# A three-stage kernel: values stored as two bf16 parts by the first stage, four pairs of the last stage loaded during the attention, and four table subtractions moved to GpSimd

### Which function is being tuned?

```
x: (2, 8, 256, 512)                        # batch, channels, features, width; all float32
n = group_norm(x, 4 groups)
q, k, v = conv1x7(Wq n + bq), ...          # per channel a 256x256 product, then a convolution along the width
q, k = rope(q), rope(k)                    # 8 heads of 32 features
a = softmax(q k^T / sqrt(256)); o = a v    # 16 units (batch x channel), each 8 heads of 512 x 512
x = x + mix1x1(Wo o + bo)                  # mixes the 8 channels
n = group_norm(x, 4 groups)
out = x + sphere_conv3x3(n) + bias         # bilinear taps that depend on the row
```

### What was edited?

In `front`, the values leave PSUM as a bf16 high part (ScalarE, as before) and a bf16 low part (a new subtraction on DVE for each of the 40 windows); V in DRAM holds both, in as many bytes. ScalarE presets the accumulator of q and k ahead of that of the values. In `attend`, the values are loaded in two parts into three buffers, and the two splitting operations of each unit are gone. After unit 13 its queue loads the first four pairs of `blend` (Z and x) into the space of q0 and k0. In `blend`, the four table subtractions go from DVE to GpSimd, `make` starts one pair later (`MAKE_FROM` 3 for 2), and ScalarE's table with the square root is loaded at the start. The four subtractions leave the DVE block, and PE and DVE take pairs 0 to 3 from `pair_tiles`.

```diff
 # front
+            def v_low(m):
+                v.wait_ge(v_high, m + 1)
+                nc.vector.tensor_tensor(vout[m % 2][:, :, 1], acc_v[0:VR], vout[m % 2][:, :, 0], ALU.subtract).then_inc(v_kept, 1)
...
                 if n < TOTAL and norm_slot(n):
                     x_low(*norm_slot(n))
+                if n:
+                    v_low(n - 1)
...
-                nc.scalar.activation(vout[m % 2][:], acc_v[0:VR], ACT.Copy).then_inc(v_kept, 1)
+                nc.scalar.activation(vout[m % 2][:, :, 0], acc_v[0:VR], ACT.Copy).then_inc(v_high, 1)
...
                 if n < TOTAL:
+                    place_qk(n)
                     place_v(n)
-                    place_qk(n)
 # attend
-        v = [sb(f"a_v{s}", [P, QT, F]) for s in range(2)]
-        vh = [sb(f"a_vh{s}", [P, QT, F], BF16) for s in range(2)]
-        vl = [sb(f"a_vl{s}", [P, QT, F], BF16) for s in range(2)]
+        VALUES = 3
+        v = [sb(f"a_v{s}", [P, QT, 2, F], BF16) for s in range(VALUES)]
+        vh, vl = ([t[:, :, part] for t in v] for part in range(2))
...
+            half = UNITS - CHANNELS
+            sp.wait_ge(col_full, STEPS * half)
+            for j in range(FH):
+                sp.wait_ge(z_stored[j], 16 * half)
+            for g in range(AHEAD):
+                zz, xx = pair_tiles(spaces, g)
+                load_mixed(sp, Z, zz, 0, g, ahead_in[g])
+                load_two(sp, T["x"], xx, 0, g, ahead_in[g])
...
-            def v_high(n):
-                act.wait_ge(v_in[n % 2], 16 * (n // 2 + 1))
-                if n >= 2:
-                    act.wait_ge(mixed, SETS * (n - 1))
-                nc.scalar.activation(vh[n % 2][:], v[n % 2][:], ACT.Copy).then_inc(v_hi, 1)
...
-            def v_low(n):
-                pool.wait_ge(v_hi, n + 1)
-                nc.gpsimd.tensor_tensor(vl[n % 2][:], v[n % 2][:], vh[n % 2][:], ALU.subtract).then_inc(v_lo, 1)
...
 # blend
-        MAKE_FROM = 2
+        MAKE_FROM = 3
...
-            for g in range(PAIRS + U):
+            for g in range(AHEAD, PAIRS + U):
                 load_pair(g)
...
+            pool.wait_ge(hi_ready, 1)
+            nc.gpsimd.tensor_tensor(side_hl[1][0:KS], side[0:KS], side_hl[0][0:KS], ALU.subtract).then_inc(lo_ready, 1)
+            pool.wait_ge(lo_ready, 1)
+            pool.wait_ge(hi_ready, 2)
+            nc.gpsimd.tensor_tensor(centre_hl[P // 2:], centre[P // 2:], centre_hl[P // 2:], ALU.subtract).then_inc(lo_ready, 1)
+            pool.wait_ge(lo_ready, 2)
+            pool.wait_ge(hi_ready, 3)
+            nc.gpsimd.tensor_tensor(l_side_hl[1][0:KS], l_side[0:KS], l_side_hl[0][0:KS], ALU.subtract).then_inc(lo_ready, 1)
+            pool.wait_ge(lo_ready, 3)
+            pool.wait_ge(hi_ready, 4)
+            nc.gpsimd.tensor_tensor(l_centre_hl[1][:], l_centre[:], l_centre_hl[0][:], ALU.subtract).then_inc(lo_ready, 1)
...
+            act.preload_act_table_set("sqrt_and_others")
             nc.scalar.activation(side_hl[0][0:KS], side[0:KS], ACT.Copy).then_inc(hi_ready, 1)
 # new helpers; AHEAD = 4
+def pair_tiles(spaces, g):
+    held = spaces[g // 2][:].bitcast(FP32)
+    return (held[:, (2 * (g % 2) + a) * 2 * W:(2 * (g % 2) + a + 1) * 2 * W].rearrange("p (t w) -> p t w", t=2) for a in range(2))
```

More of the change, by code:

```diff
@@ L195, in load_row_part, with load_two, load_mixed @@
     sp.dma_start(tile[rows, heads].rearrange("d h t o w -> d h (t o w)"), src[:, heads]).then_inc(landed, 16)
+AHEAD = 4
+def pair_tiles(spaces, g):
+    held = spaces[g // 2][:].bitcast(FP32)
+    return (held[:, (2 * (g % 2) + a) * 2 * W:(2 * (g % 2) + a + 1) * 2 * W].rearrange("p (t w) -> p t w", t=2) for a in range(2))
+def load_two(sp, src, to, b, n, landed):
+    for t in range(2):
+        sp.dma_start(to[:, t, :], src[b, :, (2 * n + t) * KR:(2 * n + t + 1) * KR].rearrange("c h w -> h c w")).then_inc(landed, 16)
+def load_mixed(sp, Z, to, b, n, landed):
+    sp.dma_start(to, Z[b, n * 2 * KR:(n + 1) * 2 * KR].rearrange("(t h) c w -> (h c) t w", t=2)).then_inc(landed, 16)
 def load_rows(sp, QK, tile, a, i, s, part, landed):
@@ L238, in front @@
         turned = sb("f_turned", [P, 2, 2 * C, OW])
-        vout = [sb(f"f_vout{s}", [VR, 2, F]) for s in range(2)]
+        vout = [sb(f"f_vout{s}", [VR, 2, 2, F], BF16) for s in range(2)]
         bias = [sb(f"f_bias{half}", [P, QKV]) for half in range(HALVES)]
@@ L299, in front @@
         v_full = sem("f_v_full")
+        v_high = sem("f_v_high")
         v_kept = sem("f_v_kept")
@@ L407, in store_v @@
                             sp.dma_start(V[b, mh * QUAD + c, column(j) + skip:column(j) + OW],
-                                         vout[m % 2][c * OW + skip:(c + 1) * OW, mh, :]).then_inc(v_stored[m % 2], 16)
+                                         vout[m % 2][c * OW + skip:(c + 1) * OW, mh].rearrange("r a f -> r (a f)")).then_inc(v_stored[m % 2], 16)
                     else:
-                        sp.dma_start(V[b, mh * QUAD:(mh + 1) * QUAD, column(j):column(j) + OW], vout[m % 2][:, mh, :]).then_inc(v_stored[m % 2], 16)
+                        sp.dma_start(V[b, mh * QUAD:(mh + 1) * QUAD, column(j):column(j) + OW], vout[m % 2][:, mh].rearrange("r a f -> r (a f)")).then_inc(v_stored[m % 2], 16)
             def store_q(g):
@@ L878, in _, with attend @@
                     clear_pad(g)
-def attend(nc, T, QK, V, Z, mixing, q0, k0, qk0_in, negmax0):
+def attend(nc, T, QK, V, Z, mixing, spaces, q0, k0, qk0_in, negmax0, ahead_in):
     with ExitStack() as ctx:
@@ L939, in attend @@
         max_in = [sem(f"a_max_in{u}") for u in range(PAIR)]
-        v_in = [sem(f"a_v_in{s}") for s in range(2)]
+        v_in = [sem(f"a_v_in{s}") for s in range(VALUES)]
         wo_in = [sem(f"a_wo_in{s}") for s in range(CHANNELS)]
-        v_hi = sem("a_v_hi")
-        v_lo = sem("a_v_lo")
         row_full = sem("a_row_full")
@@ L1046, in load_v @@
             def load_v(n):
-                if n >= 2:
-                    sp.wait_ge(v_lo, n - 1)
-                sp.dma_start(v[n % 2][:], V[entry(n), channel(n)].rearrange("(t p) f -> p t f", p=P)).then_inc(v_in[n % 2], 16)
+                if n >= VALUES:
+                    sp.wait_ge(mixed, SETS * (n - VALUES + 1))
+                sp.dma_start(v[n % VALUES][:].rearrange("p t a f -> p t (a f)"), V[entry(n), channel(n)].rearrange("(t p) f -> p t f", p=P)
+                             ).then_inc(v_in[n % VALUES], 16)
             def load_wo(i, m):
@@ L1138, in mix_set @@
                 if g == 0:
-                    pe.wait_ge(v_lo, n + 1)
+                    pe.wait_ge(v_in[n % VALUES], 16 * (n // VALUES + 1))
                 if kt == 0 and quad:
@@ L1144, in mix_set @@
                         h = g // QT * QUAD + r
-                        last = nc.tensor.matmul(mix[r * DH:(r + 1) * DH, :], vv[n % 2][:, kt, h * DH:(h + 1) * DH], part[p][:, r, :],
+                        last = nc.tensor.matmul(mix[r * DH:(r + 1) * DH, :], vv[n % VALUES][:, kt, h * DH:(h + 1) * DH], part[p][:, r, :],
                                                 start=kt == j == 0, stop=kt == QT - 1 and j == 2)
@@ L1239, in store_z @@
                 act.dma_start(Z[entry(n), j * P:(j + 1) * P, channel(n)], z[j][:]).then_inc(z_stored[j], 16)
-            pipeline(quads(KEEP, log_weight) + units(TURN + 1, keep_max) + units(TURN + 2, load_max) + units(EXP - 2, v_high) + steps(EXP, exp) + quads(KEEP, invert)
+            pipeline(quads(KEEP, log_weight) + units(TURN + 1, keep_max) + units(TURN + 2, load_max) + steps(EXP, exp) + quads(KEEP, invert)
                      + tails(TAIL + QT, keep_out) + tails(TAIL + QT + 1, store_z))
@@ L1264, in low_part, with blend @@
                 nc.gpsimd.tensor_tensor(pl[p][:, r, :], prob[p][:, r, :], ph[p][:, r, :], ALU.subtract).then_inc(lo_pool, 1)
-            pipeline(units(EXP - 1, v_low) + lows(EXP + 1, low_part, True))
-def blend(nc, T, Z, X1, XP, out, mixing, spaces):
+            pipeline(lows(EXP + 1, low_part, True))
+def blend(nc, T, Z, X1, XP, out, mixing, spaces, ahead_in):
     with ExitStack() as ctx:
@@ L1407, in step_of_tile, with ring @@
             return next(first + tiles.index(t) for bb, _, _, _, _, tiles, _, first in SEQ if bb == b and tiles is not None and t in tiles)
+        first_pairs = [list(pair_tiles(spaces, g)) for g in range(AHEAD)]
+        def ring(g):
+            return (g - AHEAD) % U, (g - AHEAD) // U + 1
         LOADS = len(list(polar_loads()))
@@ L1419, in load_pair @@
             def load_pair(g):
-                b, n, s = g // PAIRS, g % PAIRS, g % U
-                if g >= U:
+                b, n, s = g // PAIRS, g % PAIRS, (g - AHEAD) % U
+                if g >= AHEAD + U:
                     sp.wait_ge(acc_full, 2 * (g - U) + 2)
-                sp.dma_start(z[s][:], Z[b, n * 2 * KR:(n + 1) * 2 * KR].rearrange("(t h) c w -> (h c) t w", t=2)).then_inc(z_in[s], 16)
-                if g >= U:
+                load_mixed(sp, Z, z[s][:], b, n, z_in[s])
+                if g >= AHEAD + U:
```

(31 more changed lines are left out.)

### What does the profiler show before the change?

One profiled execution on the slowest core, in us unless ns is written; L12 is line 12 of the kernel. 1 busy time (PEld: TensorE's weight loads), 2 busy tenths in 40 slices (PEclk: granted clock), 3 DMA queues, 4 the chain that ended last, 5 costly groups with the idle time before them and its releaser, 6 DMA issues. The chain is left out here.

```text
span 1190.4 us, 25545 instructions
## 1 busy us (share of the span) xinstructions
PE 1064.7 (89%) x10352; PEld 565.2 (47%) x10352; DVE 818.7 (69%) x1174; ACT 712.0 (60%) x1164; POOL 767.5 (64%) x782
## 2 busy tenths in 40 slices
PE   0899999999998989999888988999976789899997
PEld 0777777777761233333333333333322345454553
DVE  5888665555569978888888888888831974444344
ACT  3877767777653666666667666666674332346345
POOL 1144455555453988999988888999994019909900
PEclk9999999999995999999999999999998899899999
DMA  9944433433356764462717344551000999765761
GB/s 304 305 131 121 124 94 108 138 100 100 90 149 152 123 155 69 81 105 58 114 38 121 76 84 78 90 98 37 19 18 28 323 346 287 237 232 160 199 205 47
DMA packets 137765, 159.05 MB, mean 134 GB/s; under 512 B 17856, under 2 KB 85712, under 8 KB 137644
## 3 DMA queue, kind: packets, MB, share of 16 engines
q1 hardware_dynamic: 114544, 122.58, 42.1%
q10 hardware_dynamic: 14560, 25.66, 6.3%
q0 software_dynamic: 8544, 9.18, 2.9%
HBM read 106.54 MB, written 52.89 MB: 134 GB/s over the span
## 5 line engine op out<-in xcount | busy, mean ns | idle before, releaser
L1264 POOL TENSOR_TENSOR a_pl<-a_prob 128x512 bf16<-128x512 f32 x416 | 442.6, 1093 | 37.5 <-ACT a_prob L1217 37.0
L1217 ACT ACTIVATE a_prob<-a_col 128x512 f32<-128x512 f32 x512 | 288.7, 596 | 150.1 <-PE a_col L1122 143.3
L1170 DVE TENSOR_REDUCE a_negmax<-a_row 128x1 f32<-128x512 f32 x384 | 246.4, 681 | 55.3 <-PE a_row L1101 54.4
L501 PE MATMUL f_acc<-f_wh,f_xhl 128*32 128x384 bf16 x2560 | 163.5, 327 | 0.0
L619 DVE TENSOR_TENSOR f_yl<-f_acc,f_yh 128x768 bf16<-128x768 f32 x80 | 76.3, 956 | 88.5 <-ACT f_yh L727 88.5
L1181 DVE TENSOR_TENSOR a_pl<-a_prob 128x512 bf16<-128x512 f32 x96 | 115.8, 1207 | 20.6 <-ACT a_prob L1217 20.6
L850 POOL TENSOR_TENSOR f_straight<-f_straight,f_turned 128x832 f32<-128x832 f32 x40 | 85.5, 2137 | 65.6 <-DVE f_turned L645 65.6
L1122 PE MATMUL a_col<-a_q,a_k 98*128 98x512 bf16 x256 | 97.8, 389 | 30.7 <-ACT a_prob L1217 26.9
L1122 PE MATMUL a_col<-q,k 98*128 98x512 bf16 x256 | 100.0, 391 | 22.3 <-ACT a_prob L1217 20.7
L1528 PE MATMUL b_acc_s<-b_xh,b_mat_h 128*104 128x512 bf16 x256 | 99.4, 388 | 10.3 <-DVE b_xl L1618 9.3
L501 PE MATMUL f_acc<-f_wl,f_xhl 128*32 128x384 bf16 x1280 | 107.7, 326 | 0.0
(11 more groups left out here) (174 smaller groups left out, 2093.2 us busy)
## 6 DMA issues: line engine op xcount, KB each, us to landing
X<-b_x ACTq DMA_DIRECT2D x16, 526.0 KB, 8.4
a_v<-V SPq DMA_DIRECT2D x16, 512.0 KB, 4.7
Z<-a_z ACTq DMA_DIRECT2D x32, 256.0 KB, 2.0
b_z<-Z SPq DMA_DIRECT2D x16, 512.0 KB, 10.7
b_x<-in_x SPq DMA_DIRECT2D x32, 256.0 KB, 10.0
b_res<-X SPq DMA_DIRECT2D x38, 208.0 KB
out<-b_y ACTq DMA_DIRECT2D x38, 208.0 KB
V<-f_vout SPq DMA_DIRECT2D x64, 104.0 KB
```

The lines of the kernel that those rows point to most:

```text
L501: last = nc.tensor.matmul(acc[half][c * KW:(c + 1) * KW, part, 0:PART], xx[g % 2][:, (half * QUAD + c) * FH + f, at], ww[half * QUAD + c][ ...
L1170: nc.vector.reduce_max(negmax[n % PAIR][:, 0, t:t + 1], row[step % ROWS][:], AX.X, negate=True).then_inc(max_done, 1)
L1217: nc.scalar.activation(prob[sets_done % RING][:, t % QUAD, :], col[step % 2][:], ACT.Exp).then_inc(exp_done, 1)
L1264: nc.gpsimd.tensor_tensor(pl[p][:, r, :], prob[p][:, r, :], ph[p][:, r, :], ALU.subtract).then_inc(lo_pool, 1)
```

### How fast was the old version?

| what | before |
|---|---|
| median time of 3 runs | 1193.09 us (1192.31 to 1193.65) |
| the profiled execution: its time, its span | 1192.17 us, 1190.4 us |
| busy share PE, DVE, ACT, POOL | 89%, 69%, 60%, 64% |
| values' high part, ScalarE L1201 (16 times) | 1.05 us each, first at 376.1 us, last at 873.5 us |
| values' low part, GpSimd L1258 (16 times) | 2.12 to 2.53 us each |
| last two stores of Z, issued | 914.7 and 919.2 us |
| first load of `blend`, issued | 921.75 us |
| issue to landing, b_z<-Z and b_x<-in_x | 10.7 and 10.0 us (median) |

### What happened to the run time?

Change in run time: -0.47%.

| | before | after |
|---|---|---|
| median time of 15 runs each | 1191.44 us | 1185.39 us |
| ratio after / before | | 0.9953, 95% interval 0.9935 to 0.9971 |
| the profiled execution: its time, its span | 1192.17, 1190.4 us | 1183.59, 1181.8 us |
| first stage (to the first maximum of `attend`) | 370.2 us | 372.7 us |
| `attend` (from there to the issue of the last store of Z) | 549.0 us | 545.7 us |

The change gains about 5.6 us (0.47% of 1190) where 20 were forecast. By stage, the two profiled executions say +2.5, -3.3 and -7.8 us, against the +1, -14 and -7 of the prediction: the attention is where the forecast fails. One execution of the kernel with four value buffers, further down, took 1777.42 us at a mean granted clock of 0.56; it is not in that kernel's ratio, and as it was the profiled one, its trace is not read.

The account below looks back on a forecast made before the run. The prediction took TensorE to set the pace in all three stages, through different waits. Attention -14, last stage -7 and first stage +1 summed to -20 us, giving 1173 us, range 1162 to 1185.

Parts of the forecast that it names:

- the 14 forecast: Attention: 13.5 us from ordinary units, with the last unit about 15 us, less 1 us for the early loads.
- Taking ScalarE's copy and GpSimd's subtraction out of each unit: Attention: TensorE's gap of 0.91 us behind the values' copy goes, as the exp waits behind it; 15 x 0.9 = 13.5 us.
- GpSimd's part counts in the last unit: Attention, last unit: without row scores, GpSimd's low parts run back to back, so its 2.1 us count.
- The early loads cost the last unit 1 us: Attention's end: loads for the last stage run beside the transfer of the last unit's maxima; 1 us taken back.
- The last stage gains 7 us: Last stage: one more pair done, about 2 us, and 4 MB fewer shorten waits for Z and X1; 7 us in all.
- the first product for the convolution matrices comes hardly earlier: Last stage: the matrices wait for GpSimd's four subtractions, 13 us behind ScalarE's first copy.
- The first stage loses 1 us: First stage: 40 subtractions of some 0.65 us fit into DVE's idle time; only the end gives about 1 us.
- the way to the other side: First stage: new subtraction delays the next window's high part, costing TensorE 24 us, 1197 us; chance of slower 0.05.

### Why the prediction missed: the gain was there, and two late transfers of maxima took most of it back

The change splits the values in the first stage instead of in each unit of the attention, and loads four pairs of the last stage early. 20 us were forecast (1173 us); the measured gain is 5.6 us (1185.39 against 1191.44 us, ratio 0.9953). **The main cause of the small gain: the change moved bulk loads onto the small transfer of maxima for which each unit's scores wait. TensorE's waits for it grew from 2.6 to 13.6 us in all.** With only the loads reordered (a fourth value buffer, the early loads after the last maxima, the loads at the start after the second unit's maxima), the same kernel took 1171.35 us, ratio 0.9845 (0.9796 to 0.9894). In its profile units 1, 14 and 15 (counted from 0) take 14.6 us less than after the change alone, about the 14.4 us that were missing. That 1171.35 is so close to the forecast of 1173 is in part luck: the attention's 17.6 us gained there, for the 14 forecast, hold 3.8 us of a clock that no term of the forecast named (see the item on the last unit).

Step by step:

- *Taking ScalarE's copy and GpSimd's subtraction out of each unit is worth 0.9 us a unit, 13.5 us for 15 units.* Right, and read from the right place: the gap of TensorE behind the copy, and not the 2.5 us of GpSimd's subtraction. Units 3 to 13 went from 33.20 to 32.24 us, and TensorE's waits for the exp fell from 47.6 to 33.4 us in all. GpSimd was 90% busy there, but had room; had it been the limit, a unit would have become up to 2.5 us shorter.
- *GpSimd's part counts in the last unit, 2.1 us.* Not there. With the waits taken away the last unit takes 28.91 us against 28.94. What was gained lies behind it and is of another kind: from the last exp to the last store 10.9 us instead of 14.6. Before, TensorE's last products there (two groups of eight) ran for the most part at the half clock, after the change at the full one (1.99 us each). The same part takes 10.9 us in the kernel before with nothing but a later fourth load of values, where GpSimd's subtraction is still in each unit. So the 3.8 us are a matter of where a half-clock stretch falls, and no run shows that taking the subtraction out is what moved it. The second group in the kernel before, then in that kernel with the later load:

```profile
914.71 3.78 PE L1159 MATMUL a_out<-a_oT,a_wo 128*128 128x256 f32 x8 [0.78 <-ACT a_z L1235]
```

```profile
918.67 2.00 PE L1161 MATMUL a_out<-a_oT,a_wo 128*128 128x256 f32 x8 [0.78 <-ACT a_z L1237]
```

- *The early loads cost the last unit 1 us, because they run beside its maxima.* This is the first of the two steps that failed: the term was 1 us and measured 7.2 us. The collision was named, but its size was set without a row. TensorE waited 4.51 us, and its granted clock was at half for 10.2 us from 874 us on; units 14 and 15 took 7.2 us more than in the run in which only these loads were held until the maxima had landed, and that run was 5.5 us faster. The profile before had the numbers for an estimate: the loads of Z and x took 10 us to land where the DMA engines were full, and the kernel already waited 2.6 us for unit 2's maxima while q and k were being loaded.
- *The loads at the start of the attention: no term, so nothing.* This is the second step that failed, left out altogether: the load of values had a wait on `v_lo`, and that semaphore went with the subtraction. Its replacement, `mixed` with three buffers, releases the fourth load 8 us later (5.7 us counted from the start of the stage), and everything behind it in SyncE's queue moves along. The wait for unit 2's maxima went from 2.6 to 9.1 us, unit 1 from 34.88 to 41.58 us. The same wait put alone into the kernel before made it 7.9 us slower (ratio 1.0066, 1.0047 to 1.0084); in its profile the wait for these maxima is 6.8 us and unit 1 is 4.4 us longer.
- *The last stage gains 7 us, and the first product for the convolution matrices comes hardly earlier.* About right. Counted from the last store of Z, the stage takes 263.4 instead of 271.2 us, that product comes after 16.8 us instead of 17.9, the first window after 49.9 instead of 57.2. The timeline of the kernel after shows what the product waits for:

```profile
923.88 3.35 POOL L1498 TENSOR_TENSOR b_side_l<-side,b_side_h 96x1664 bf16<-96x1664 f32 x1 [14.48 <-ACT b_side_h L1714]
927.31 3.34 POOL L1501 TENSOR_TENSOR b_centre_hl<-centre,b_centre_hl 64x1664 bf16<-64x1664 f32 x1
930.73 2.12 POOL L1504 TENSOR_TENSOR b_l_side_l<-b_l_side,b_l_side_h 96x1024 bf16<-96x1024 f32 x1
932.92 2.12 POOL L1507 TENSOR_TENSOR b_l_centre_l<-b_l_centre,b_l_centre_h 128x1024 bf16<-128x1024 f32 x1
935.19 0.51 PE L1550 MATMUL b_made<-b_side_h,b_l_side_h 96*128 96x416 bf16 x1 [5.03 <-POOL b_l_centre_l L1507]
```

  The four subtractions take 10.9 us (13 were estimated), and ScalarE's table load of 1.28 us stands ahead of them. In the profiles of the reordered kernels the stage takes 264.4 to 267.0 us, so 4 to 8 us are gained. One profile is uncertain here by some 2 us: the kernel before with only the later fourth load of values has the same last stage and took 269.3 us for it.
- *The first stage loses 1 us, unless the new subtraction delays ScalarE (24 us, the way to the other side).* It lost 2.5 us. The subtraction takes 0.68 us on DVE, for the 0.65 taken. ScalarE's preset does wait for the subtraction, as this wait from 60 to 190 us of the kernel after shows:

```profile
ACT f_acc_v L799 <- DVE f_vout L676: 23.9, 17, 2.4
```

  In the first ten windows, where DVE also takes the statistics of the second entry, most windows take about 8.35 us instead of 7.57 on ScalarE, which falls up to 6.2 us behind. TensorE falls at most 2.8 us behind, and 2.3 us of that stay. The mechanism of the rival acts, but mainly where DVE has this extra work. No run isolates this part.

That the maxima are issued by ScalarE and the bulk by SyncE does not keep them apart: 2.5 us from issue to landing when next to nothing else travels, 8.0 and 13.1 us from issue to use beside the loads. The Trainium skill, page "DMA: Bandwidth & Descriptors", section "Issuing engines are not separate DMA queues", says that DMAs started by different engines run on the same 16 DMA engines and interleave; the trace agrees.

What stays open: how much of the loss in the last two units belongs to the wait. Unit 14 lost 4.5 us, which is the wait; unit 15 lost 2.7 us (31.60 against 28.92 us with the loads held back), which is the half clock. But a half-clock stretch of 6.8 us in these units also appeared without any such wait, in the profile with a fourth value buffer and the early loads held back (from 866 us) and in that of the kernel before with only the later fourth load (from 880 us). It cost 2.0 us in each, so the wait need not be the only cause of the low clock there.

### What carries over to other kernels?

When a change removes an operation, look up who waited on its semaphore: a load that loses its release gets another one, and every load behind it in that queue moves. Before adding or moving bulk loads, list the small transfers on which the path depends (here one a unit, issued some 4 to 5 us before its use) and let the bulk wait for their landing; that cost a line or two each here and together was worth more (12.9 us, by the ratios) than the change's own measured gain (5.6 us). An estimate of a collision needs a row as much as any other term: the wait that the old kernel already had at such a place is the first to read.

### What did the runs show of the hardware?

TensorE's granted clock fell to the lower of its two levels (1.2 instead of 2.4 GHz) around its waits for the maxima. After the change such stretches of 10.2 us begin at 444 and 874 us, both during a wait. At the first, most of the stretch lies inside the wait, so that unit 2 takes 33.56 us, as without the long wait (33.53); at the second, most of it lies behind the wait and costs unit 15 2.7 us. Before the change, and with the wait down to 1.8 us, the stretch at unit 2 was 3.4 us. The Trainium skill, page "TensorE: Matmul & The Clock Gate", section "Part 1: The HAM clock gate (the "warmup" mystery)", says that the low level is the default and activity releases it; the trace agrees in that these two stretches began when TensorE stood still. A stretch can begin without such a wait too: with a fourth value buffer and the early loads held back, one of 6.8 us began at 866.0 us, while TensorE's longest pause in the 8 us before it was 1.07 us.

In the attention's tail, before the change most of the last two groups of products ran at the low level (2.98 and 3.78 us), after it all at the full one (1.99 us each), which was 2.8 of the 3.8 us gained between the last exp and the last store.

The DMA engines at a share of 0.88 moved 122 GB/s from 441 to 451 us (loads of q and k), and at a share of 1.06 they moved 270 GB/s from 871 to 881 us (loads of Z and x). The loads of q and k keep them nearly as full with under half of the bytes, and the maxima came later beside them (13.1 us from issue to use, for 8.0).
